# Node degrees in a graph kernel's first pass: counted per group of 40 destinations and spread by one-hots per group, with window offsets loaded without assertion

## What was changed

A group's destinations lie in a window of 40, so a degree is first counted within the window: the one-hot of a chunk's destinations (40 columns) is used as the weights of a matmul with one column of ones, and the eight chunks of a group add into one column of PSUM (partition = place in the window). For sparse groups that one-hot is there already (float32); for dense groups a new one is made, one operation of 128 x 320 for a group. ScalarE copies these five columns together with the sparse sums. In the next block VectorE makes two one-hots per group over 40 partitions, the second multiplied by the counts, and five matmuls spread the counts into the bank of all degrees. The offsets' loads lose their check. After the loop the last block's counts are spread in the same way.

```diff
@@ TensorE
-            def count_edges(count, j, degrees_of):
+            def count_edges(count, j):
                 pe.wait_ge(s_hot, count)
                 pe.wait_ge(s_cnt, count)
                 pe.sem_inc(s_gate)
-                for _, q in degrees_of:
-                    nc.tensor.matmul(psum[:, 7, 0:NT], deg_at[:, q, 0:P], deg_at[:, q, P:DEGW], start=False, stop=False)
                 nc.tensor.matmul(psum[:, j % RING, 0:HALF * SPAN], lo_at[:, j % RING, :], hot[:, j % RING, :],
                                  start=True, stop=True).then_inc(s_built, 1)
...
                 g = k * UNIT // UNITS
+                at = SPARSE * WIN + DENSE + g
                 for u in range(UNIT):
+                    nc.tensor.matmul(psum[0:WIN, 6, at:at + 1], onehot0[:, k % SLOTS0, u, :], ones[:, 0:1],
+                                     start=False, stop=False)
                     last = nc.tensor.matmul(psum[:, 6, g * WIN:(g + 1) * WIN], rows0[:, k % SLOTS0, u, :],
                                             onehot0[:, k % SLOTS0, u, :], start=False,
                                             stop=(k == UNITS0 - 1 and u == UNIT - 1))
...
+            def dense_counts(c, g):
+                pe.wait_ge(s_ohd, c * DENSE + (g + 1))
+                at = SPARSE * WIN + g
+                for u in range(UNITS):
+                    last = nc.tensor.matmul(psum[0:WIN, 6, at:at + 1], onehot_d[:, u, :], ones16, start=False, stop=False)
+                last.then_inc(s_ohdu, 1)
+
+            def count_degrees(c):
+                pe.wait_ge(s_deg, c + 1)
+                for g in range(GROUPS0):
+                    last = nc.tensor.matmul(psum[:, 7, 0:NT], deg_at[:, g, 0:P], deg_at[:, g, P:DEGW], start=False, stop=False)
+                last.then_inc(s_degu, 1)
...
-                            count_edges(c * (HALVES * STEPS) + (STEPS + ph * STEPS + j + 1), j, degree_chunks(ph, j))
+                            count_edges(c * (HALVES * STEPS) + (STEPS + ph * STEPS + j + 1), j)
+                            if j == 7:
+                                dense_counts(c, ph)
+                            if ph == 0 and j == 12:
+                                count_degrees(c)
@@ ScalarE
-                            nc.scalar.activation(sums0_sb[:, DCH * SPAN:SUMS0], psum[:, 6, 0:SPARSE * WIN], ACT.Copy)\
+                            act.wait_ge(s_deg, c + 1)
+                            nc.scalar.activation(sums0_sb[:, DCH * SPAN:SUMS0], psum[:, 6, 0:SIDE], ACT.Copy)\
                                 .then_inc(s_sums, 1)
@@ VectorE
             def make_nodes(at, value):
-                nodes = dst_ext[:, bass.ds(at, CHUNKS0)].rearrange("p (g u) -> p g u", u=UNITS)
-                base = meta[:, 1, bass.ds(at + (CHUNKS0 - GROUPS0), GROUPS0)].unsqueeze(2)\
-                    .to_broadcast([P, GROUPS0, UNITS])
-                linked(nc.vector.tensor_tensor(node_i.rearrange("p (g u) -> p g u", u=UNITS), nodes, base, ALU.add), value)
+                base = meta[0:WIN, 1, bass.ds(at + (CHUNKS0 - GROUPS0), GROUPS0)]
+                linked(nc.vector.tensor_scalar(node_i, base, lane[0:WIN, :], None, ALU.add), value)
...
-            def make_hot(count, half, j, degrees_of):
+            def make_degree_hots(c, groups):
+                if 0 in groups:
+                    dve.wait_ge(s_degu, c + 1)
+                for g in groups:
+                    nc.vector.tensor_scalar(deg_at[:, g, 0:P], counter[0:WIN, 0:P], node_lo[:, g:g + 1], None, ALU.is_equal)
+                    count = sums0_sb[0:WIN, SUMS0 - GROUPS0 + g:SUMS0 - GROUPS0 + g + 1]
+                    last = nc.vector.tensor_scalar(deg_at[:, g, P:DEGW], counter[0:WIN, 0:NT], node_hi[:, g:g + 1], count,
+                                                   ALU.is_equal, ALU.mult)
+                if GROUPS0 - 1 in groups:
+                    last.then_inc(s_deg, 1)
+
+            def make_dense_onehot(c, b, g):
+                dve.wait_ge(s_ohdu, c * DENSE + (g + 1))
+                cols = bass.ds(b * CHUNKS0 + g * UNITS, UNITS)
+                nc.vector.tensor_tensor(
+                    onehot_d, dst_ext[:, cols].unsqueeze(2).to_broadcast([P, UNITS, WIN]),
+                    iota_cur[:, :].unsqueeze(1).to_broadcast([P, UNITS, WIN]), ALU.is_equal).then_inc(s_ohd, 1)
+
+            def make_hot(count, half, j):
                 dve.wait_ge(s_built, count)
-                for k, q in degrees_of:
-                    nc.vector.tensor_scalar(deg_at[:, q, 0:P], counter[:, 0:P], node_lo[:, k:k + 1], None, ALU.is_equal)
-                    nc.vector.tensor_scalar(deg_at[:, q, P:DEGW], counter[:, 0:NT], node_hi[:, k:k + 1], None, ALU.is_equal)
...
                     meta[0:1, 1, bass.ds(at + DCH, NWIN)].bitcast(I32), engines=[mybir.EngineType.DVE],
-                    min_val=0, max_val=NPAD)
+                    min_val=0, max_val=NPAD, skip_runtime_bounds_check_because="windows are kept within 0 and NPAD")
...
-                            make_hot(c * (HALVES * STEPS) + (STEPS + ph * STEPS + j + 1), (ph + 1) % HALVES, j,
-                                     degree_chunks(ph, j))
+                            if j == 2:
+                                make_dense_onehot(c, b, ph)
+                            make_hot(c * (HALVES * STEPS) + (STEPS + ph * STEPS + j + 1), (ph + 1) % HALVES, j)
...
+                                if 3 <= j < 3 + GROUPS0:
+                                    make_degree_hots(c, [j - 3])
...
             w = load_windows(0)
+            make_nodes(0, end0 * CHAIN0 + 4)
+            make_degree_hots(end0, range(GROUPS0))
```

More of the change, by code:

```diff
@@ L249, in graph_kernel @@
         DEGW = P + NT
-        deg_at = carve0((RING + 1) * DEGW // 2).bitcast(BF16).rearrange("p (r n) -> p r n", r=RING + 1)
+        deg_at = carve0(GROUPS0 * DEGW // 2)[0:WIN, :].bitcast(F16).rearrange("w (g n) -> w g n", g=GROUPS0)
+        onehot_d = carve0(UNITS * WIN // 2).bitcast(BF16).rearrange("p (u w) -> p u w", u=UNITS)
+        ones16 = carve0(1).bitcast(BF16)[:, 0:1]
         rows0 = carve0(SLOTS0 * UNIT * C).rearrange("p (s u c) -> p s u c", s=SLOTS0, u=UNIT)
@@ L255, in graph_kernel @@
         assert ring0 + XBUF * BLK <= taken0[0]
-        SUMS0 = DCH * SPAN + SPARSE * WIN
+        SUMS0 = DCH * SPAN + SPARSE * WIN + GROUPS0
+        SIDE = SPARSE * WIN + GROUPS0
         sums0_sb = carve0(SUMS0)
@@ L260, in graph_kernel @@
         key, key_lo, valid, valid2 = (carve0(DCH) for k in range(4))
-        node_i, nhi_i, nlo_i = (carve0(CHUNKS0).bitcast(I32) for k in range(3))
-        node_hi, node_lo = (carve0(CHUNKS0) for k in range(2))
+        node_i, nhi_i, nlo_i = (carve0(GROUPS0)[0:WIN, :].bitcast(I32) for k in range(3))
+        node_hi, node_lo = (carve0(GROUPS0)[0:WIN, :] for k in range(2))
         base_f = arena[:, ring0 - NG0:ring0]
@@ L318, in graph_kernel, with __init__ @@
         class Pass:
-            def __init__(self, name):
-                self.idx_full = sems(f"{name}_idx_full", SLOTS)
-                self.rows_full = sems(f"{name}_rows_full", SLOTS)
+            def __init__(self, name, loads=SLOTS, slots=SLOTS):
+                self.idx_full = sems(f"{name}_idx_full", loads)
+                self.rows_full = sems(f"{name}_rows_full", slots)
                 self.onehot = sem(f"{name}_onehot_ready")
@@ L328, in __init__ @@
                 self.done = sem(f"{name}_done")
-        p0, p1, p2 = Pass("p0"), Pass("p1"), Pass("p2")
+        p0, p1, p2 = Pass("p0", HALVES, SLOTS0), Pass("p1"), Pass("p2")
         s_dwin = sems("p1_dst_window_full", SLOTS)
@@ L348, in graph_kernel @@
         s_cmin = sem("s_chunk_minima_ready")
-        s_cms = sem("s_chunk_minima_stored")
-        s_cmb = sem("s_chunk_minima_spread")
+        s_cmb = sem("s_chunk_minima_stored_and_spread")
         s_xin = sems("s_x_block_loaded", XBUF)
@@ L356, in graph_kernel @@
         s_split = sem("s_x_low_parts")
+        s_ohd = sem("p0_dense_window_one_hot")
+        s_ohdu = sem("p0_dense_window_counted")
+        s_deg = sem("p0_degree_one_hots")
+        s_degu = sem("p0_degrees_counted")
         s_win0 = sem("p0_windows_ready")
@@ L423, in graph_kernel @@
         TILE2 = NT - NB0
[L425 to L430, removed]
         assert HALVES * UH * UNIT <= SLOTS * UNITS and UH == SLOTS0 and UNITS % UNIT == 0
@@ L478, in _ @@
             sp.wait_ge(s_cmin, 1)
-            sp.dma_start(chunk_min.rearrange("(c g) u -> g c u", g=P), chunk_lo).then_inc(s_cms, 16)
-            sp.wait_ge(s_cms, 16)
+            sp.dma_start(chunk_min.rearrange("(c g) u -> g c u", g=P), chunk_lo).then_inc(s_cmb, 16)
+            sp.wait_ge(s_cmb, 16)
             sp.wait_ge(s_pv, 1)
@@ L742, in gathered_sums @@
                     pe.wait_ge(s_sums, c + 1)
-                    nc.tensor.matmul(psum[:, 6, 0:SPARSE * WIN], zero16[:, 0:P], zero16[:, 0:SPARSE * WIN],
+                    nc.tensor.matmul(psum[:, 6, 0:SIDE], zero16[:, 0:P], zero16[:, 0:SIDE],
```

(20 more changed lines are left out.)

## What the kernel has to compute

```python
def _L0_gnn_ref(x, W1, b1, W2, src, dst):
    n = x.shape[0]
    x1 = x @ W1.T + b1
    x2 = x @ W2.T
    deg = segment_sum(ones(src.shape[0]), dst, num_segments=n)[:, None]
    agg = segment_sum(x2[src], dst, num_segments=n)
    return (x1 - x2) * deg + agg

x = _layernorm(x + _L0_gnn_ref(x, W1, b1, W2, src, dst))
x = _layernorm(x + _L1_gnn_ref(x, edge_index, ...))   # an edge MLP and a normalised sum
```

## Baseline

| | before |
|---|---|
| median of three | 9306.04 us (9302.9 to 9315.91) |
| the profiled execution's own time, its span | 9313.69 us, 9311.7 us |
| TensorE matmuls busy | 6315.4 us (68%) |
| VectorE busy | 5245.8 us (56%) |
| GpSimd busy | 6267.2 us (67%) |
| ScalarE busy | 2558.6 us (27%) |
| mean granted TensorE clock | 0.719 |

### One profiled run, no edit

One profiled execution on the slowest core, in us unless ns is written; L12 is line 12 of the kernel. 1 busy time (PEld: TensorE's weight loads), 2 busy tenths in 40 slices (PEclk: granted clock), 3 DMA queues, 4 the chain that ended last, 5 costly groups with the idle time before them and its releaser, 6 DMA issues. The chain is left out here.

```text
span 9311.7 us, 221620 instructions
## 1 busy us (share of the span) xinstructions
PE 6315.4 (68%) x64450; PEld 5558.0 (60%) x64450; DVE 5245.8 (56%) x25185; ACT 2558.6 (27%) x6005; POOL 6267.2 (67%) x6512
## 2 busy tenths in 40 slices
PE   4777777777777766666666666666666657777776
PEld 3666666666666665555555555555555546666665
DVE  7777777777777775333333333333333347777777
ACT  3333333333333334222222222222222221111112
POOL 5555555555555556777777777777777767777775
PEclk7888888888888886555555555555555559999999
DMA  3111111111111135444444444444444446666665
GB/s 104 46 47 45 46 48 46 45 47 46 46 46 46 45 66 155 112 112 113 113 112 112 114 112 112 113 113 113 112 114 113 112 124 179 178 178 178 178 178 142
DMA packets 904348, 945.92 MB, mean 102 GB/s; under 512 B 301996, under 2 KB 744230, under 8 KB 903658
## 3 DMA queue, kind: packets, MB, share of 16 engines
q0 software_dynamic: 261520, 544.21, 21.1%
q1 hardware_dynamic: 353577, 254.51, 9.7%
q10 hardware_dynamic: 288818, 143.56, 5.5%
HBM read 769.12 MB, written 175.69 MB: 101 GB/s over the span
## 5 line engine op out<-in xcount | busy, mean ns | idle before, releaser
L620 POOL DMA_INDIRECT arena<-table,idx x4444 | 4259.1, 958 | 1384.0 <-issue 1352.5
L632 POOL DMA_INDIRECT arena<-in_x_dram,idx x1944 | 1848.7, 951 | 1488.7 <-PE psum L750 885.6
L974 ACT ACTIVATE arena<-psum 128x294 bf16<-128x294 f32 x2608 | 1087.5, 417 | 2138.6 <-PE psum L736 1965.1
L842 PE MATMUL psum<-ident,arena 128*40 128x128 f32 x3248 | 760.6, 415 | 1182.7 <-DVE arena L1204 1182.7
L1447 DVE TENSOR_TENSOR arena<-psum,arena 128x512 f32<-128x512 f32 x404 | 279.4, 692 | 2256.9 <-DMA arena<-table,idx 2249.8
L779 PE MATMUL psum<-arena,y_all 128*128 128x96 bf16 x15876 | 1508.4, 218 | 0.0
L850 PE MATMUL psum<-arena 40*128 40x64 f32 x6464 | 1403.0, 408 | 0.3
L850 PEld LDWEIGHTS psum<-arena 40*128 40x128 f32 x6464 | 1348.0, 317 | 44.4 <-ACT arena L1041 14.8
L779 PE MATMUL psum<-arena 128*128 128x96 bf16 x7938 | 1348.6, 219 | 0.0
L779 PEld LDWEIGHTS psum<-arena,y_all 128*128 128x128 bf16 x15876 | 1271.0, 106 | 48.4
L842 PEld LDWEIGHTS psum<-ident,arena 128*40 128x40 f32 x3248 | 438.7, 145 | 1381.9 <-issue 1231.0
(11 more groups left out here) (217 smaller groups left out, 8629.7 us busy)
## 6 DMA issues: line engine op xcount, KB each, us to landing
edge_rows<-arena ACTq DMA_DIRECT2D x404, 320.0 KB, 2.9
arena<-edge_rows SPq DMA_DIRECT2D x404, 320.0 KB
arena<-table,idx POOLq DMA_INDIRECT x4444
arena<-src_lo SPq DMA_DIRECT2D x406, 160.0 KB
arena<-in_x_dram,idx POOLq DMA_INDIRECT x1944
arena<-x_pad SPq DMA_DIRECT2D x162, 64.0 KB
x_part<-arena ACTq DMA_DIRECT2D x162, 64.0 KB
table<-arena SPq DMA_DIRECT2D x14, 672.0 KB, 5.0
```

Source lines behind the costliest of these rows:

```text
L620: pool.indirect_dma_start(out=place[:, s, u, :], out_offset=None, in_=table, in_offset=bass.IndirectOffsetOnAxis(idx[:, s, u:u + 1], 0)).t ...
L632: pool.indirect_dma_start(out=rows0[:, k % SLOTS0, u, :], out_offset=None, in_=x, in_offset=bass.IndirectOffsetOnAxis(idx0[:, q:q + 1], 0) ...
L842: last = nc.tensor.transpose(oh_psum(at % 2)[:, u * P:(u + 1) * P], onehot[:, at, u, :], ident[:, :])
L974: nc.scalar.activation(cnt[:, half * HALF:(half + 1) * HALF, j * SPAN:(j + 1) * SPAN], psum[:, j % RING, 0:HALF * SPAN].rearrange("p (h d) ...
```

## On the chip

The edit saved 4.9% of the run time.

| | before | changed |
|---|---|---|
| median | 9305.1 us (four runs) | 8850.08 us (8841.33 to 8857.97, four runs) |
| ratio | | 0.9509 (95% interval 0.9492 to 0.9525) |
| span of the profiled execution | 9311.7 us | 8847.5 us |
| TensorE matmuls busy | 68% | 75% |
| VectorE busy | 56% | 51% |

The kernel is faster by 455 us, where 730 us were forecast; 8,850 us lies outside the range of 8,440 to 8,700 us. A block is the distance between the first VectorE operations of two blocks, over 80 blocks: (2941.8 - 121.4) / 80 after, (3406.4 - 126.4) / 80 before. It fell by 5.74 us, and 81 times that is 465 us: the change of the whole time lies in the first pass.

What follows compares the result with a forecast made beforehand. The limit was to move from VectorE to GpSimd's gathers (30.1 us a block), TensorE nearly as long. With waits, a block of 32 us instead of 41.0 saves 9.0 x 81 = 730 of 9,306 us: 8,575 us, between 8,440 and 8,700.

Steps and rivals of the forecast that it cites:

- The pause at the top of a block: First pass, VectorE between blocks: 9.17 us of 19 asserted register loads become bare loads of about 2 us.
- VectorE alone would need about 25 us: First-pass block on VectorE: 41.0 - 9.2 - 12.4 + 3.5 + 2, about 25 us, so the limit moves.
- GpSimd's gathers set a floor of 30.1 us a block: First pass: 24 gathers x 1.25 us = 30.1 us; no block shorter, bounding the gain at 885 us.
- TensorE would need about 30 us: First-pass block on TensorE: 29.3 us busy, less clock cost and 40 short products, plus 24 float32 products; about 30 us.
- the stated bound: TensorE's 24 new float32 count products, two passes each at 0.14 us: at most 6.9 us a block, probably half.
- 40 short products: Products taken off TensorE's 29.3 us busy time in each first-pass block; the prediction gave them no separate time.
- The way to a slower kernel: TensorE, often interrupted, gets half its clock throughout: 55 us a block, near 10,470 us; chance of slower 0.03.
- the gathers or their slots held the changed kernel: Rival in the experiments: GpSimd's 24 gathers x 1.25 us and slot waits limit; loads alone not under 8850 us.
- each product has its price wherever it stands: Rival in the experiments, on TensorE's counts and sums: grouping them stays within 50 us of 8850 us.

## Looking back

### Why the prediction was wrong

The main cause of the measured gain is the load of the 19 window offsets without run-time checks: alone it takes the kernel before from 9,315 to 8,672 us. The main cause of the smaller gain of the whole change is the order of the new matmuls on TensorE, where 40-column counts (24 a block, for the gathered groups) alternate with the old 128-column sums: with the same matmuls grouped, four counts and then four sums, the changed kernel takes 8,528 us instead of 8,850.

- **The pause at the top of a block.** Forecast: 9.17 us of checked loads shrink to 2 us. Right: VectorE shows 1.97 us there in the changed kernel, and a block of the kernel before with nothing but this edit went from 41.00 to 33.07 us.
- **VectorE alone would need about 25 us.** Right: in the changed kernel it waits 10 us of a block of 35.26 us for TensorE, which leaves 25.
- **GpSimd's gathers set a floor of 30.1 us a block.** Right: without the 24 counts the block is 30.67 us, with the counts grouped and in one bfloat16 pass it is 30.57 us, and in both TensorE waits for gathered rows (52.9 and 33.1 us in 880 us).
- **TensorE would need about 30 us.** Wrong, and this is the step that failed. The 24 counts were priced at no more than 0.14 us for each of 48 passes, 6.9 us in all, and probably half of that. A gathered unit (four sums, and in the changed kernel four counts between them; six units a block) in fact grew from 0.94 to 2.16 us at the full clock, 7.3 us a block: twice what went into the sum, and above the stated bound. TensorE is busy for 33 of 34.65 us, and the block became 35.26 us instead of 32. The counts themselves stayed within the bound, 0.16 to 0.17 us each, 4.4 us a block with the later start of the first one. The other 2.9 us are the old sums, which became dearer: 0.35 us between two counts where one took 0.20 us among its like. The price had been read from rows where like matmuls follow one another, and for the sums it held nothing.
- **What the sum left out.** The change also puts 16 counts for the dense groups and five spreading matmuls on TensorE, 1.2 us a block, for which the prediction had no term. They take back most of the 40 short products that it struck out, which stepped by about 0.04 us each.
- **Splitting the failed term.** Of the 1.22 us that a unit grew by, grouping takes back 0.63 us (2.16 to 1.53 us) and a single bfloat16 pass for the counts 0.21 us; the last 0.38 us (0.94 to 1.32 us) is what four counts in a row in one pass still add. So the order is half of the term. In the whole kernel grouping gives back 322 us and the single pass without grouping 170 us, while leaving the counts out altogether gives no more than 362 us (8,488 us): at about 30.6 us a block the gathers set the time and hide the rest.
- **What the degree part is worth.** By the prediction's terms it was the step from 33.8 us, the 41.0 us with only the loads changed, to 32. In the order given it cost 178 us on top of the cheaper loads (8,850 against 8,672 us). By itself, with the checks left in, it changed nothing (ratio 0.9999, 0.999 to 1.0009): the pause at the top was 1.8 us shorter and the rest of the block, where VectorE waits for TensorE, as much longer, two effects that cancel by chance. Grouped, it gains 144 us on top of the loads (8,528 against 8,672 us).
- **The way to a slower kernel**, half the clock throughout, did not come: the granted clock over 600 to 2600 us, inside the first pass, rose from 0.83 to 0.93 as the pause in each block shortened.

So the engines and their order were seen rightly (VectorE's limit goes, the gathers' floor stays, TensorE comes close to it), and one term of TensorE's sum was too small, by enough that TensorE and not GpSimd set the block. With the counts grouped the term is 6 x (1.53 - 0.94) = 3.5 us a block, the half of 6.9 us that the prediction went by, and the kernel lands at 8,528 us, inside the range.

The order was not the only candidate. That the gathers or their slots held the changed kernel fell with the loads alone, which ran the same gathers in 33.07 us a block; that each product has its price wherever it stands fell with the grouping.

Why alternation costs this much is not shown, only that it does. Counts and sums differ in the columns of their weights (40 and 128), in the columns that are streamed (one and 40) and in the partitions of PSUM that they write, and no run varies one of these by itself. The Trainium skill, on the page "TensorEngine Tiling (Array Packing)", section Key Properties, says that changing the tiling mode drains TensorE. No run here shows whether these matmuls change it. What the trace has would fit: a sum before a count takes 0.15 us more than a sum before a sum, and a count behind a full-width matmul starts 0.21 us after it, a spreading matmul (40 rows, 128 columns of weights) 0.23 us, where a full-width one starts 0.13 us after. The drain stays a possible reading.

### What to carry to other kernels

Work moved to an engine that is nearly the next limit must be priced in its new neighbourhood: here small matmuls with narrow weights, put between wide ones, also made the wide ones dearer (0.35 us instead of 0.20), and putting the narrow ones together gave 322 us back. When a change has two parts, ask of each what it gains after the other: here the cheap edit (loads without checks) held all the gain, and the large one was worth nothing until its order was changed. A floor worked out for another engine (24 gathers x 1.25 us = 30.1 us a block) is worth having, since it tells when to stop: the two fastest kernels stand 0.5 to 0.6 us above it.

### What the runs showed of the hardware that was not expected

- A count (weights of 40 columns, one column streamed) put between two sums (weights of 128 columns, 40 streamed) costs 0.21 us more for each such insertion: 0.63 us for the three that grouping removes from a unit of four counts and four sums, the same with counts in float32 and in bfloat16.
- The second pass of a float32 count costs 0.21 / 4 = 0.05 us in either order. The type is the smaller part.
- The 19 register loads held VectorE for 1.37 us without run-time checks (the kernel before with that edit alone; 1.97 us in the changed kernel). With the checks they held it for 9.17 us in the kernel before and for 7.37 us in the one with only the degree part. The profile pages of those two differ in the queue that fetches instructions (packets, MB, share). The kernel before:

```profile
q14 instruction: 420, 3.44, 0.1%
```

and the changed kernel with the checks back:

```profile
q14 instruction: 20, 0.16, 0.0%
```

That is 400 packets more, about five for each of 81 blocks. With either part of the change alone they are gone (19 and 20 packets). That they are what lengthens the load by 1.8 us would fit, but no run isolates it.
